# Cross-attention and gated FFN, one core: x of batch 0 on two queues, softmax denominators in column halves, shifts ahead of the output product, one gelu moved up

## The chip, the cores and the metric

One core of one Trainium2 chip runs the whole kernel. The metric is the device time of one execution in microseconds (us), the median of several executions. A profiled execution gives the span from the first to the last instruction and every instruction's start and length.

## What is computed

```python
x = x + xattn(layernorm(x), ctx)      # x [2, 512, 128], ctx [2, 32, 96], 16 heads of 8
x = x + ffn(layernorm(x))

# xattn: q = x Wq' + bq; k, v = ctx Wk' + bk, ctx Wv' + bv; softmax(q k' / sqrt(8)) v; then Wo, bo
# ffn:   xn = rmsnorm(x) * norm_scale; logits = xn wg + bg; the best 4 of 16 experts, softmax gates
#        h = xn w1[e] + b1[e]; a = min(h_even, 7); b = clip(h_odd, -7, 7)
#        y = (a * sigmoid(1.702 a) * (b + 1)) w2[e] + b2[e]; the sum of y over experts by gate
```

All 16 experts are computed for all tokens; a gate of zero takes out those not chosen.

## The kernel before

Tokens are in four tiles t of 128 for each batch b. The work is five instruction streams written out by hand, one per engine (SyncE, GpSimd, VectorE, ScalarE, TensorE), which meet at semaphores. An engine runs its stream in the order written, so each `wait_ge` also holds up everything behind it. There is no planner: the order of the calls at the end of each stream (lines 384 to 441 GpSimd, 663 to 740 VectorE, 843 to 910 ScalarE, 1138 to 1236 TensorE) is the schedule.

**Loading.** SyncE issues x of batch 0 (L279), x of batch 1 (L280), then small tables; ScalarE issues the context `cx` (L745) and the table `pk` (identity, Wq, masks; L746). SyncE then waits for ctx, pk and x of batch 0 before it issues the expert weights (L285 to L298).

**Attention.** `NORM_STEPS` are the units of normalisation: step 0 is tiles 0 and 1 of batch 0, step 1 tiles 2 and 3, step 2 all of batch 1. VectorE takes `moments` (L449) and `variances` (L455, L457), GpSimd the power -1/2 (`power`, L334), VectorE then writes `xl` (`normalise`, L463). TensorE transposes (`project`, L933), multiplies by Wq (`queries`, L943) and by block-diagonal keys (`scores`, L952), with ScalarE copies between (L756, L761). The 16 heads are 4 groups g; one bank of PSUM holds the scores of one group for 512 tokens. VectorE takes a block maximum (`maximum`, L487); GpSimd spreads it over a diagonal (`spread_maximum`, L342; VectorE does one, L493); TensorE subtracts it as a matmul (`shift`, L964); ScalarE takes the exponential into `pr` (L772). `SHIFTS` is the order of the groups: 0, 1, 3, 2, then batch 1's 4 to 7. `denominator` (L973) and `values` (L980) multiply `pr` by ones and by V with a 32-column weight for each group. VectorE turns the denominators round (`invert`, L500, L502) and multiplies (`divide`, L509, L515). `add_x` (L993) puts x plus bias into the bank in which `combine` (L1002) adds the product with Wo. GpSimd's `add_bias` (L352) adds bo to x, batch by batch. `warm_up` (L919) is TensorE work with no use but to keep it busy.

**Second norm and router.** `moments_2` and `variances_2` (L534, L540, L544), GpSimd's `power_12` (L366), VectorE's `renormalise` (L556), TensorE's `transpose_xn` (L1015), ScalarE's `high_part` (`xh`, L797), VectorE's `low_part` (L565), then logits (L1038, L1045) and VectorE's `choose`, `find` and `weigh` (L573 to L620). ScalarE's `keep_x1` (L766) copies the residual out of PSUM and `high_half` (L803) rounds expert weights; GpSimd's `split` (L360) takes the remainder. `b1p` and `lmb` (L407, L408) are small GpSimd bias tables that the FFN needs.

**FFN.** Step n is expert n % 16 of batch n // 16, 32 in all. TensorE's `up(n)` is an odd half and an even half of three matmuls each (L1094, L1095, L1098), `down(n)` follows three steps later (L1134). ScalarE's `activate(n)` is the gelu of the even half (L823), and the even half of step n + 2 waits for it, since they share a bank; for the steps in `ON_SCALAR` (6 and 7 among them, 5 not) ScalarE also clips the odd half (L832, L835). VectorE forms `pg` (L640, L644) and `sg` (L654). Batch 1's second norm is worked in between: VectorE's statistics, GpSimd's power and products (L366, L431, L433), ScalarE's `renormalise_1` (L788), called as `renormalise_1(0, 2)`, `step(5)`, `renormalise_1(2, T)`, `step(6)`; then `transpose_xn(2)` and `high_part(2)`.

Of the kernel before, what the change touches and what calls it, by code (L numbers as in the profile page):

```python
# [50 lines left out]
WARM = (9, 3)  # L51
# [40 lines left out]
def build(nc, x, first, later, ctx, rows, b2, w1, w2, b1, out):  # L92
    gate_rows = nc.dram_tensor("gate_rows", (E, B, N), FP32).ap()
    st = ExitStack()
    with st:
# [107 lines left out]
        DEN = [bank[2], bank[6]]  # L203
        OV = [bank[3], bank[1]]
        WO = [[bank[4], bank[2]], [bank[1], bank[1]]]
# [13 lines left out]
        x_in = [sem(f"x_in{b}") for b in range(B)]  # L219
# [58 lines left out]
        def _(sp):  # L278
            sp.dma_start(x_sb[:, 0], x[0].rearrange("(p t) c -> p t c", t=T)).then_inc(x_in[0], 16)  # L279
            sp.dma_start(x_sb[:, 1], x[1].rearrange("(p t) c -> p t c", t=T)).then_inc(x_in[1], 16)  # L280
# [6 lines left out]
            sp.wait_ge(x_in[0], 16)  # L287
            for q in range(QUADS):
# [35 lines left out]
        def _(pool):  # L324
# [22 lines left out]
            def add_bias(b):  # L347
                if b:
                    pool.wait_ge(xl1_made, T)
                else:  # L350
                    pool.wait_ge(xl_made, T)
                nc.gpsimd.tensor_tensor(x_sb[:, b], x_sb[:, b],  # L352
                                        row_sb[:, 0:D].unsqueeze(1).to_broadcast([P, T, D]),
                                        ALU.add).then_inc(xb_made, 1)
# [34 lines left out]
            nc.gpsimd.tensor_tensor(pick[:], ident[:, GH:GH + E], ident[:, GL:GL + E], ALU.add).then_inc(pick_made, 1)  # L389
            power(2)  # L390
            spread_maximum(0)
# [4 lines left out]
            pool.wait_ge(rows_in, 32)  # L396
            add_bias(0)
# [7 lines left out]
            power_12(0)  # L405
            pool.wait_ge(b1_in, 16)
            nc.gpsimd.tensor_scalar(b1p[:], b1_sb[:, E:2 * E], 1.0, None, ALU.add).then_inc(b1p_made, 1)  # L407
            nc.gpsimd.tensor_scalar(lmb[:], b1_sb[:, E:2 * E], -1.0, LIMIT, ALU.mult, ALU.add).then_inc(lmb_made, 1)  # L408
            power_12(1)
            for e in range(4):  # L410
                split(e)
            add_bias(1)
# [32 lines left out]
        def _(dve):  # L445
            def moments(b, lo, hi):
                dve.wait_ge(x_in[b], 16)
                for t in range(lo, hi):
                    nc.vector.bn_stats(stats[:, b, t], x_sb[:, b, t]).then_inc(stats_made, 1)  # L449
# [48 lines left out]
            def invert(b):  # L498
                dve.wait_ge(den_psum, b + 1)
                nc.vector.transpose(den[:], DEN[b][:]).then_inc(den_made, 1)  # L500
                dve.wait_ge(den_made, b + 1)
# [15 lines left out]
            def residual_1():  # L517
                dve.wait_ge(wo_psum, len(NORM_STEPS))
                dve.wait_ge(xb_made, B)
# [148 lines left out]
            moments(1, 0, 2)  # L668
            normalise(0)
            normalise(1)  # L670
            moments(1, 2, 4)
# [16 lines left out]
            renormalise(0)  # L688
            base_variances(0)
            renormalise(1)  # L690
# [53 lines left out]
        def _(act):  # L744
            act.dma_start(cx[:], ctx).then_inc(ctx_in, 16)  # L745
            act.dma_start(pk[:], first).then_inc(pk_in, 16)  # L746
# [107 lines left out]
            for e in range(3):  # L854
                high_half(e)
            exponential(4)
            high_half(3)
            exponential(5)
            for e in range(4, 7):
                high_half(e)  # L860
            exponential(6)
            keep_x1(0)
            exponential(7)
            keep_x1(1)
            high_half(7)
            high_half(8)
# [16 lines left out]
            for n in range(2, 5):  # L883
                step(n)
            renormalise_1(0, 2)
            step(5)
# [28 lines left out]
        def _(pe):  # L915
# [51 lines left out]
            def denominator(b, g):  # L967
                if b == 0:
                    pe.wait_ge(keys_made, 1)
                pe.wait_ge(pr_made, G if b else max(2, SHIFTS.index(g) + 1))  # L970
                if b:
                    pe.wait_ge(pr_made, B * G)
                inst = nc.tensor.matmul(DEN[b][g * GD:(g + 1) * GD, :], KEYS[:].rearrange("p j d -> p (j d)"),  # L973
                                        pr[:, b, g], start=True, stop=True)
                if g == SHIFTS[G - 1 + b * G] - b * G:
                    inst.then_inc(den_psum, 1)

            def values(b, g):
                pe.wait_ge(pr_made, B * G if b else max(2, SHIFTS.index(g) + 1))
# [5 lines left out]
            def add_x(i):  # L985

                _, lo, hi = NORM_STEPS[i]
# [294 lines left out]
```

## Time and profile before

| | |
|---|---|
| median of 3 executions | 112.60 us (112.23 to 112.64) |
| the profiled execution, its own time | 112.34 us |
| its span, first to last instruction | 110.5 us |
| mean granted TensorE clock | 0.998 |
| busy: TensorE, VectorE, ScalarE, GpSimd | 93%, 83%, 52%, 36% |

Between the span and the execution's own time lie 1.84 us of launch and end. In the rows below PE is TensorE's matmuls, PEld its weight loads, DVE VectorE, ACT ScalarE, POOL GpSimd, SP SyncE; a q behind a name is the engine's queue. A row of the timeline merges neighbours of one kind; its x is their number. What stands in square brackets is how long the engine sat idle before, and what ended that.

### The profile page before, as it was taken

The page shows a single profiled execution, that of the slowest core. Times are in us where ns is not written, and L with a number is a line of the kernel's source. Part 1 is how long each engine was busy: PE and PEld are TensorE (multiplying, and loading weights), DVE is VectorE, ACT ScalarE, POOL GpSimd, SP SyncE. Part 2 cuts the span into 40 slices and gives each one's busy share as a digit, 9 for nine tenths or more (in the row PEclk, how much of TensorE's full clock was granted, in tenths as well). Part 3 has the DMA queues.
Part 4 walks back from the last instruction along what each step waited for, and adds up shares of the span by engine and source line. Part 5 has one row for each costly group of instructions (what it writes and reads, how often), then busy time and mean ns, then how long its engine had stood idle before and what let it go on. Part 6 is the DMA issues. An engine that isn't in the chain of part 4 may idle for free.

```text
span 110.5 us, 1505 instructions
## 1 busy us (share of the span) xinstructions
PE 103.2 (93%) x422; PEld 64.8 (59%) x423; DVE 91.2 (83%) x220; ACT 57.6 (52%) x108; POOL 40.0 (36%) x61
## 2 busy tenths in 40 slices
PE   5989999799999999699999999999999999999980
PEld 2544433647574866378576666666667666666640
DVE  0597987967999999458999999988987888788871
ACT  4223775957979560995499644228622442224300
POOL 1162999699669919980280000004000000000000
PEclk9999999999999999999999999999999999999999
DMA  2869993000001898602200007998363220000002
GB/s 65 296 176 274 236 351 116 3 6 0 0 0 32 254 297 277 185 22 95 95 0 3 0 12 227 235 271 277 100 191 138 99 81 0 0 0 0 0 0 95
DMA packets 8615, 12.46 MB, mean 113 GB/s; under 512 B 1104, under 2 KB 3968, under 8 KB 8608
## 3 DMA queue, kind: packets, MB, share of 16 engines
q1 hardware_dynamic: 8320, 12.06, 36.4%
q10 hardware_dynamic: 288, 0.32, 0.9%
q8 instruction: 3, 0.05, 0.2%
q14 instruction: 4, 0.03, 0.1%
HBM read 11.79 MB, written 0.59 MB: 112 GB/s over the span
## 4 chain that ended last, share of the span: by engine, by line
PE 55%; DVE 22%; ACT 9%; issue 6%; DMA 3%; POOL 2%; DVEq 0%; ACTq 0%; POOLq 0%
PE bank L1134 17%; PE bank L1095 8%; PE bank L1098 8%; PE bank L1094 8%; PE bank L973 3%; DVE pg L640 3%; DMA x_sb<-in_x 3%; PE bank L964 2%; DVE sg L654 2%; PE bank L952 2%; DVE pg L644 2%; DVE bt L627 2%; ACT ge L823 2%; PE bank L943 1%; ACT xh L797 1%
## 5 line engine op out<-in xcount | busy, mean ns | idle before, releaser
L823 ACT ACTIVATE ge<-bank,b_sb 128x512 f32<-128x512 f32 x32 | 21.8, 685 | 27.3 <-PE bank L1098 27.3
L1094 PE MATMUL bank<-xh,w1h 128*128 128x512 f32 x64 | 34.4, 537 | 1.0 <-ACT ge L823 1.0
L1134 PE MATMUL bank<-sg,w_sb 128*128 128x512 f32 x62 | 31.5, 595 | 0.1
L1098 PE MATMUL bank<-xlo,w1h 128*128 128x512 f32 x64 | 25.4, 397 | 0.0
L1095 PE MATMUL bank<-xh,w1l 128*128 128x512 f32 x64 | 25.3, 396 | 0.0
L654 DVE SCALAR_TENSOR_TENSOR sg<-ge,pg 128x512 f32<-128x512 f32 x31 | 22.2, 717 | 1.2 <-ACT ge L823 1.0
L627 DVE TENSOR_SCALAR bt<-bank,b1p 128x512 f32<-128x512 f32 x24 | 18.0, 750 | 4.4 <-PE bank L1098 4.4
L1094 PEld LDWEIGHTS bank<-xh,w1h 128*128 128x128 f32 x64 | 12.1, 189 | 8.8 <-DVE bt L627 3.1
L1095 PEld LDWEIGHTS bank<-xh,w1l 128*128 128x128 f32 x64 | 12.1, 189 | 6.5 <-issue 4.8
L644 DVE SCALAR_TENSOR_TENSOR pg<-bt,gates 128x512 f32<-128x512 f32 x23 | 15.8, 687 | 0.0
L1134 PEld LDWEIGHTS bank<-sg,w_sb 128*128 128x128 f32 x62 | 11.5, 188 | 4.3 <-issue 1.4
L1098 PEld LDWEIGHTS bank<-xlo,w1h 128*128 128x128 f32 x64 | 12.0, 188 | 2.9
L360 POOL TENSOR_TENSOR w1l<-w_sb,w1h 128x256 fp32r<-128x256 f32 x16 | 12.5, 813 | 1.9 <-DVE gate L620 1.9
L342 POOL TENSOR_TENSOR mxd<-mx,pk 128x512 fp32r<-128x512 f32 x7 | 7.6, 1118 | 2.4 <-DVE mx L487 2.4
L441 POOL TENSOR_TENSOR o_sb<-sum,baseT 128x512 f32<-128x512 f32 x1 | 1.3, 1278 | 18.2 <-ACT sum L903 18.2
L919 PE MATMUL bank<-warm 128*128 128x512 bf16 x18 | 6.4, 481 | 1.2 <-DVE warm L663 1.2
L640 DVE SCALAR_TENSOR_TENSOR pg<-bt,gates 128x512 f32<-128x512 f32 x6 | 4.1, 688 | 2.5 <-ACT bt L835 2.5
L835 ACT ACTIVATE bt<-bt,two_l 128x512 f32<-128x512 f32 x8 | 5.8, 726 | 0.3
L772 ACT ACTIVATE pr<-bank 128x512 f32<-128x512 f32 x8 | 4.6, 600 | 2.4 <-PE bank L964 2.3
L832 ACT ACTIVATE bt<-bank,lmb 128x512 f32<-128x512 f32 x8 | 5.4, 680 | 0.7 <-PE bank L1098 0.7
L803 ACT CAST w1h<-w_sb 128x256 fp32r<-128x256 f32 x16 | 5.6, 412 | 0.0
L487 DVE TRANSPOSE_TENSOR_REDUCE mx<-bank 128x16 f32<-128x512 f32 x8 | 5.0, 685 | 0.6 <-PE bank L952 0.6
(121 smaller groups left out, 121.3 us busy)
## 6 DMA issues: line engine op xcount, KB each, us to landing
gates<-gate_rows SPq DMA_DIRECT2D x29, 256.0 KB, 4.2
w_sb<-in_w SPq DMA_DIRECT2D x4, 512.0 KB, 6.4
w_sb<-in_w SPq DMA_DIRECT2D x4, 256.0 KB, 6.7
x_sb<-in_x SPq DMA_DIRECT2D x2, 256.0 KB, 3.5
out<-o_sb SPq DMA_DIRECT2D x1, 256.0 KB, 3.5
out<-o_sb SPq DMA_DIRECT2D x2, 128.0 KB, 1.8
cx<-in_ctx ACTq DMA_DIRECT2D x1, 160.0 KB, 3.4
pk<-in_first ACTq DMA_DIRECT2D x1, 148.5 KB, 4.0
```

The costliest lines, as they stand in the source:

```text
L342: nc.gpsimd.tensor_tensor(mxd[:, g].rearrange("p (n t) -> p n t", t=SQ), mx[:, b, g].unsqueeze(2).to_broadcast([P, NB, SQ]), par("token_ma ...
L360: nc.gpsimd.tensor_tensor(w1_of(w1l, e), w1_of(w1_sb, e), w1_of(w1h, e).bitcast(FP32), ALU.subtract).then_inc(w1l_made, 1)
L627: nc.vector.tensor_scalar(bt[n % NS][:], HB[n % 2][:], b1p[:, n % E:n % E + 1], LIMIT + 1.0, ALU.add, ALU.min).then_inc(bt_made, 1)
L640: nc.vector.scalar_tensor_tensor(pg[n % 2][:], bt[n % NS][:], 1.0 - LIMIT, weights[:], ALU.add, ALU.mult).then_inc(pg_made, 1)
L644: nc.vector.scalar_tensor_tensor(pg[n % 2][:], bt[n % NS][:], 1.0 - LIMIT, weights[:], ALU.max, ALU.mult).then_inc(pg_made, 1)
L654: nc.vector.scalar_tensor_tensor(sg[n % NS][:], ge[n % NS][:], GELU_AT_LIMIT, pg[n % 2][:], ALU.min, ALU.mult).then_inc(sg_made, 1)
L823: nc.scalar.activation(ge[n % NS][:], HA[n % 2][:], ACT.Gelu_apprx_sigmoid, bias=b1_sb[:, n % E:n % E + 1]).then_inc(ge_made, 1)
L919: nc.tensor.matmul(bank[at][:], warm[:, 0:P], warm[:], start=True, stop=True)
L1094: nc.tensor.matmul(dst[:], high, xh[:, b], start=True, stop=False)
L1095: nc.tensor.matmul(dst[:], low, xh[:, b], start=False, stop=False)
L1098: nc.tensor.matmul(dst[:], high, xlo[:, b], start=False, stop=True).then_inc(done, 1)
L1134: nc.tensor.matmul(ACC[b][:], w2_sb[:, e], sg[n % NS][:], start=False, stop=last, skip_group_check=True).then_inc(down_done, 1)
```

## The change

ScalarE issues tiles 2 and 3 of batch 0's x as its first transfer, ahead of `cx`; SyncE issues tiles 0 and 1, then `pk`, then x of batch 1. VectorE scales batch 0 before it looks at batch 1. GpSimd adds the bias to x in three steps (`NORM_STEPS`), two of them ahead of the spreads. TensorE's stream is reordered between batch 0's last shift and the second transposes: `add_x(0)` first, the denominators of batch 0 in two column halves in two banks, both shifts 6 and 7 ahead of the product they stood behind. Three fill-in matmuls go: two of the three between the value products and the first transposes, one of the two between the second norm's transposes. ScalarE casts four weights instead of three before batch 1's exponentials, and these then run as four in a row. Gelu 5 goes ahead of `renormalise_1(0, 2)`.

```diff
-WARM = (9, 3)
+WARM = (9, 1)
...
-        DEN = [bank[2], bank[6]]
-        OV = [bank[3], bank[1]]
-        WO = [[bank[4], bank[2]], [bank[1], bank[1]]]
+        FIRST_DEN = [bank[2], bank[5]]
+        DEN = bank[6]
+        OV = [bank[4], bank[1]]
+        WO = [[bank[3], bank[2]], [bank[1], bank[1]]]
...
-            sp.dma_start(x_sb[:, 0], x[0].rearrange("(p t) c -> p t c", t=T)).then_inc(x_in[0], 16)
-            sp.dma_start(x_sb[:, 1], x[1].rearrange("(p t) c -> p t c", t=T)).then_inc(x_in[1], 16)
+            sp.dma_start(x_sb[:, 0, 0:T // 2], x[0].rearrange("(p t) c -> p t c", t=T)[:, 0:T // 2]
+                         ).then_inc(x_in[0], 16)
+            sp.dma_start(pk[:], first).then_inc(pk_in, 16)
+            sp.dma_start(x_sb[:, 1], x[1].rearrange("(p t) c -> p t c", t=T)).then_inc(x_in[2], 16)
...
+            sp.wait_ge(x_in[1], 16)
...
-            def add_bias(b):
-                if b:
+            def add_bias(i):
+                b, lo, hi = NORM_STEPS[i]
+                if b == 0:
+                    pool.wait_ge(xl_made, hi)
+                else:
                     pool.wait_ge(xl1_made, T)
-                else:
-                    pool.wait_ge(xl_made, T)
-                nc.gpsimd.tensor_tensor(x_sb[:, b], x_sb[:, b],
+                nc.gpsimd.tensor_tensor(x_sb[:, b, lo:hi], x_sb[:, b, lo:hi],
...
+            pool.wait_ge(rows_in, 32)
+            add_bias(0)
             power(2)
+            pool.wait_ge(xl1_made, T)
+            add_bias(1)
             spread_maximum(0)
             spread_maximum(1)
             spread_maximum(2)
             spread_maximum(4)
             spread_maximum(5)
-            pool.wait_ge(rows_in, 32)
-            add_bias(0)
             spread_maximum(6)
             spread_maximum(7)
...
             power_12(0)
+            power_12(1)
             pool.wait_ge(b1_in, 16)
...
-            power_12(1)
...
-            add_bias(1)
+            add_bias(2)
...
             def invert(b):
-                dve.wait_ge(den_psum, b + 1)
-                nc.vector.transpose(den[:], DEN[b][:]).then_inc(den_made, 1)
-                dve.wait_ge(den_made, b + 1)
+                if b:
+                    dve.wait_ge(den_psum, 3)
+                    nc.vector.transpose(den[:], DEN[:]).then_inc(den_made, 1)
+                    dve.wait_ge(den_made, 3)
+                else:
+                    for i, cols in enumerate(HALVES):
+                        dve.wait_ge(den_psum, i + 1)
+                        nc.vector.transpose(den[:, cols], FIRST_DEN[i][:, cols]).then_inc(den_made, 1)
+                    dve.wait_ge(den_made, 2)
...
-            moments(1, 0, 2)
             normalise(0)
             normalise(1)
-            moments(1, 2, 4)
+            moments(1, 0, 4)
...
             renormalise(0)
+            renormalise(1)
             base_variances(0)
-            renormalise(1)
...
+            act.dma_start(x_sb[:, 0, T // 2:T], x[0].rearrange("(p t) c -> p t c", t=T)[:, T // 2:T]
+                          ).then_inc(x_in[1], 16)
             act.dma_start(cx[:], ctx).then_inc(ctx_in, 16)
-            act.dma_start(pk[:], first).then_inc(pk_in, 16)
...
-            for e in range(3):
+            for e in range(4):
                 high_half(e)
             exponential(4)
-            high_half(3)
             exponential(5)
-            for e in range(4, 7):
+            exponential(6)
+            exponential(7)
+            keep_x1(0)
+            high_half(4)
+            keep_x1(1)
+            for e in range(5, 9):
                 high_half(e)
-            exponential(6)
-            keep_x1(0)
-            exponential(7)
-            keep_x1(1)
-            high_half(7)
-            high_half(8)
             high_part(0)
...
-            for n in range(2, 5):
+            for n in range(2, 6):
                 step(n)
             renormalise_1(0, 2)
-            step(5)
             renormalise_1(2, T)
...
+            def first_denominator(g, i):
+                pe.wait_ge(keys_made, 1)
+                pe.wait_ge(pr_made, max(3 if i else 2, SHIFTS.index(g) + 1))
+                inst = nc.tensor.matmul(FIRST_DEN[i][g * GD:(g + 1) * GD, HALVES[i]],
+                                        KEYS[:].rearrange("p j d -> p (j d)"), pr[:, 0, g, HALVES[i]],
+                                        start=True, stop=True)
+                if g == SHIFTS[G - 1]:
+                    inst.then_inc(den_psum, 1)
...
             def values(b, g):
-                pe.wait_ge(pr_made, B * G if b else max(2, SHIFTS.index(g) + 1))
+                pe.wait_ge(pr_made, B * G if b else G)
...
             def add_x(i):
...
+                pe.wait_ge(xb_made, i + 1)
                 if i == 0:
-                    pe.wait_ge(xb_made, 1)
-                    pe.wait_ge(pr_made, G)
-                else:
-                    pe.wait_ge(den_made, 1)
+                    pe.wait_ge(pr_made, 2)
+                else:
+                    pe.wait_ge(den_made, 2)
...
-            for g in SHIFTS[0:G]:
-                denominator(0, g)
-            shift(4)
+            add_x(0)
+            for i in range(2):
+                for g in SHIFTS[0:G - 1]:
+                    first_denominator(g, i)
+            for i in range(2):
+                first_denominator(SHIFTS[G - 1], i)
             for g in SHIFTS[0:G]:
                 values(0, g)
+            shift(4)
             shift(5)
-            add_x(0)
             add_x(1)
+            shift(6)
             combine(0)
-            shift(6)
+            shift(7)
             combine(1)
-            shift(7)
             for g in range(G):
-                denominator(1, g)
+                denominator(g)
             transpose_xn(0)
+            pe.wait_ge(oT_made, 2)
+            warm_up(1, 4)
             pe.wait_ge(x1_kept, 1)
-            warm_up(2, 4)
-            pe.wait_ge(oT_made, 2)
             transpose_xn(1)
```

## Rows read from the trace of the kernel before

**Rows 1.** Windows by stage: length, busy of each engine (instructions), granted clock, DMA share, GB/s.

```profile
0.00:26.39 26.39, 23.31 (x113) 11.81 (x115) 19.08 (x65) 14.86 (x36) 17.52 (x32) 1.00 0.54 159
...
31.20:44.10 12.90, 12.71 (x55) 8.69 (x54) 12.55 (x29) 7.56 (x14) 10.02 (x16) 1.00 0.60 182
44.10:61.50 17.40, 16.41 (x66) 10.91 (x64) 13.54 (x40) 14.06 (x25) 8.23 (x9) 1.00 0.19 65
61.50:106.70 45.20, 45.18 (x165) 29.99 (x166) 40.20 (x64) 17.00 (x28) 1.28 (x1) 1.00 0.34 100
```

**Rows 2.** The chain that ended last: start us, us, what.

```profile
0.72 3.23 DMA x_sb<-in_x
...
19.23 0.86 PE bank L993 x4
...
22.31 1.39 PE bank L973 x8
```

**Rows 3.** Transfers: times to landing of x, the issue of cx.

```profile
DMA to landing us min/median/max: 3.2/3.5/3.8
...
cx<-in_ctx ACTq DMA_DIRECT2D x1, 160.0 KB, 3.4
```

**Rows 4.** Windows of the transfers, columns as in rows 1: x with cx, and w2.

```profile
3.00:3.50 0.50, 0.50 (x3) 0.16 (x2) 0.00 (x0) 0.00 (x0) 0.00 (x0) 1.00 1.08 402
...
8.50:9.25 0.75, 0.59 (x3) 0.10 (x1) 0.42 (x3) 0.68 (x2) 0.61 (x1) 1.00 1.17 300
```

**Rows 5.** Timeline to 13 us, VectorE, GpSimd and TensorE's scores.

```profile
6.00 1.12 DVE L463 TENSOR_SCALAR xl<-x_sb,mv,rstd 128x128 f32<-128x128 f32 x4
...
7.03 0.49 DVE L449 BATCH_NORM_STATS2 stats<-x_sb 128x6 f32<-128x128 f32 x2
...
9.15 1.12 DVE L463 TENSOR_SCALAR xl<-x_sb,mv,rstd 128x128 f32<-128x128 f32 x4 [0.33 <-POOL rstd L334]
10.52 2.51 DVE L487 TRANSPOSE_TENSOR_REDUCE mx<-bank 128x16 f32<-128x512 f32 x4 [0.25 <-PE bank L952]
...
5.04 1.44 POOL L334 TENSOR_TENSOR rstd<-ve,half 128x2 f32<-128x2 f32 x2 [4.00 <-DVE ve L457]
...
8.08 1.04 POOL L334 TENSOR_TENSOR rstd<-ve,half 128x4 f32<-128x4 f32 x1 [0.88 <-DVE ve L457]
...
9.32 1.14 PE L952 MATMUL bank<-qT,KBD 32*128 32x512 f32 x8 [0.23 <-ACT qT L761]
```

**Rows 6.** Timeline, GpSimd from 17 us: the bias and the tables.

```profile
17.04 1.28 POOL L352 TENSOR_TENSOR x_sb<-x_sb,row_sb 128x512 f32<-128x512 f32 x1
...
22.26 0.28 POOL L407 TENSOR_SCALAR b1p<-b_sb 128x16 f32<-128x16 f32 x1
...
22.91 0.73 POOL L366 TENSOR_TENSOR r<-v2b,half 128x2 f32<-128x2 f32 x1
```

**Rows 7.** Timeline 15 to 25 us: denominators, shift 4, exponential 7, second high part.

```profile
15.38 2.00 PE L973 MATMUL bank<-pr,KEYS 128*32 128x512 f32 x8
17.30 0.50 PE L964 MATMUL bank<-mxd,LESS 128*128 128x512 f32 x1
...
22.31 0.84 PE L973 MATMUL bank<-pr,KEYS 128*32 128x512 f32 x3 [0.84 <-ACT pr L772]
...
17.41 0.72 DVE L500 STREAM_TRANSPOSE den<-bank 128x512 f32<-128x512 f32 x1 [0.67 <-PE bank L973]
...
21.55 0.62 ACT L772 ACTIVATE pr<-bank 128x512 f32<-128x512 f32 x1
...
24.84 0.48 ACT L797 ACTIVATE xh<-bank,pk 128x256 fp32r<-128x256 f32 x1
```

**Rows 8.** Timeline from 44 us: ScalarE's renormalise_1 and gelu 5, TensorE's even half 7.

```profile
44.10 0.88 ACT L788 ACTIVATE xl<-x,nmr,r 128x128 f32<-128x128 f32 x2 [3.47 <-POOL nmr L433]
44.89 0.67 ACT L823 ACTIVATE ge<-bank,b_sb 128x512 f32<-128x512 f32 x1
...
45.61 0.50 PE L1094 MATMUL bank<-xh,w1h 128*128 128x512 f32 x1 [0.97 <-ACT ge L823]
```

**Rows 9.** Timeline, the first two runs of fill-in matmuls.

```profile
1.17 3.63 PE L919 MATMUL bank<-warm 128*128 128x512 bf16 x9 [1.17 <-DVE warm L663]
...
5.31 0.81 PE L919 MATMUL bank<-warm 128*128 128x512 bf16 x3
```

More of the change, by code:

```diff
@@ L218, in build @@
         pk2_in = sem("pk2_in")
-        x_in = [sem(f"x_in{b}") for b in range(B)]
+        x_in = [sem(f"x_in{i}") for i in range(3)]
         ctx_in = sem("ctx_in")
@@ L345, in spread_maximum @@
                                         ALU.mult).then_inc(mxd_pool, 1)
-            def add_bias(b):
-                if b:
+            def add_bias(i):
[3 more added lines that the diff above has]
+                else:
                     pool.wait_ge(xl1_made, T)
-                else:
-                    pool.wait_ge(xl_made, T)
-                nc.gpsimd.tensor_tensor(x_sb[:, b], x_sb[:, b],
-                                        row_sb[:, 0:D].unsqueeze(1).to_broadcast([P, T, D]),
+                nc.gpsimd.tensor_tensor(x_sb[:, b, lo:hi], x_sb[:, b, lo:hi],
+                                        row_sb[:, 0:D].unsqueeze(1).to_broadcast([P, hi - lo, D]),
                                         ALU.add).then_inc(xb_made, 1)
@@ L446, in moments @@
             def moments(b, lo, hi):
-                dve.wait_ge(x_in[b], 16)
+                dve.wait_ge(x_in[2 if b else lo * 2 // T], 16)
                 for t in range(lo, hi):
@@ L518, in residual_1 @@
                 dve.wait_ge(wo_psum, len(NORM_STEPS))
-                dve.wait_ge(xb_made, B)
+                dve.wait_ge(xb_made, len(NORM_STEPS))
                 nc.vector.tensor_tensor(x1[:, 1], WO[1][0][:].rearrange("p (t c) -> p t c", c=D), x_sb[:, 1],
@@ L965, in shift, with denominator @@
                                  skip_group_check=True).then_inc(shifted_psum, 1)
[L967 to L975, printed above, removed]
+            def first_denominator(g, i):
[6 more added lines that the diff above has]
+                    inst.then_inc(den_psum, 1)
+            def denominator(g):
+                pe.wait_ge(pr_made, B * G)
+                inst = nc.tensor.matmul(DEN[g * GD:(g + 1) * GD, :], KEYS[:].rearrange("p j d -> p (j d)"),
+                                        pr[:, 1, g], start=True, stop=True)
+                if g == G - 1:
                     inst.then_inc(den_psum, 1)
             def values(b, g):
-                pe.wait_ge(pr_made, B * G if b else max(2, SHIFTS.index(g) + 1))
+                pe.wait_ge(pr_made, B * G if b else G)
                 inst = nc.tensor.matmul(OV[b][g * GD:(g + 1) * GD, :], VBD[:, b, g].rearrange("p j d -> p (j d)"),
@@ L1073, in spread_gates @@
                 else:
-                    pe.wait_ge(den_made, 2)
+                    pe.wait_ge(den_made, 3)
                 nc.tensor.matmul(GB[e][:], pick[:, e:e + 1].to_broadcast([P, P]), gX[:, 0], start=True,
```

## The prediction

> **What bounds the kernel now.** I read the windows by stage first. Up to 26.39 us TensorE is busy for 23.31 of 26.39 us, yet part of that is fill-in work: no engine is full, so a chain of waits sets the pace. From 61.50 to 106.70 us it is busy for 45.18 of 45.20 us, and nothing in the change touches that stretch. Between them, 31.20 to 44.10 us has TensorE at 12.71 of 12.90 and 44.10 to 61.50 us at 16.41 of 17.40, so one stall of about a microsecond lies there [rows 1]. What the change can give must come from the head and from that one stall; whatever it gives is then carried to the end, since all later work is queued behind semaphores and the expert weights have long landed.
>
> The chain of waits says what the head waits for. It opens with 3.23 us of the transfer of x; later it runs through TensorE's own order, as in the 0.86 us of `add_x` that stand in front of the output product [rows 2].
>
> **x earlier.** x of batch 0 (256 KB) lands after 3.2 us, at 3.95; `cx` was issued beside it on the other queue and lands after 3.4 [rows 3]. So the two share the transfer engines. While they do, 402 GB/s flow [rows 4]. With `cx` behind x, some 140 KB leave the way: 0.35 us at 402 GB/s. Against that stand shorter runs, 1 KB instead of 2 KB; with w2's 512-byte runs the stretch still moves 300 GB/s [rows 4]. At that lower rate the 256 KB take 0.85 us where about 396 KB now take 0.98 us, a gain of only 0.13. The ends are 0 (the number of packets decides, and it stays the same) and 0.6 us (all of x at twice its present share). I take 0.35, nearer to the measured joint rate. `cx` then lands some 0.3 us later, near 4.45. The value products need it; they and the one remaining fill-in matmul end near 5.7, ahead of the first transposes near 5.9. `pk` moves from ScalarE's queue to SyncE's, ahead of x of batch 1. It lands earlier than now, and x of batch 1 still lands before its statistics are wanted, since those move back.
>
> The Trainium skill ("DMA: Bandwidth & Descriptors", Specifications) has transfers at line rate from 512 bytes upward, by which 1 KB runs cost nothing. By that rule the gain stays 0.35 and the sum below 110.84. The row speaks against it, since w2's 512-byte runs reach 300 of 402 GB/s; with the row's rate for 1 KB runs too, the sum would be 111.06. The same page ("Issuing engines are not separate DMA queues") says that issuing on two engines saves only sequencer time. By that, the split is worth nothing by itself, only the place of `cx` counts, and the end of 0.6 falls away.
>
> **Scaling at once.** Batch 0's four scalings now start at 6.00, after two statistics of batch 1, while the first power is done at 5.76. The other two wait for the second power, which ends at 6.48 in any order (1.44 us for the two) [rows 5]. So the first pair starts 0.2 us sooner and the second pair gains nothing: no gain at the scores. The price comes after: two of batch 1's four statistics are no longer done early, which puts 0.4 us into VectorE's work between 7.03 and batch 1's variances. GpSimd's power (1.04 us) and batch 1's scalings (9.15, 1.12 us) move back by 0.4 against the x landing. VectorE then comes to the first maximum at about 10.6 less 0.35, where the scores are ready at 10.46 less 0.35. So 0.1 is lost and the maxima gain 0.25 us [rows 5].
>
> **The bias.** GpSimd adds it over 512 columns in 1.28 us, between the spreads of batch 1 [rows 6]. Halved, it is 0.65 us each. The first half goes into GpSimd's idle 0.88 us ahead of `power(2)` [rows 5] and costs nothing there; if the bias rows landed late, `power(2)` would be behind it. The second half waits for batch 1's scalings, then ends at nearly the moment at which the first maximum is out: at most 0.1 us. In return the spreads of groups 6 and 7 are ready 1.28 us sooner relative to the rest.
>
> **Denominators in halves.** The last of the eight matmuls starts after exponential 2 and the whole ends at 17.38; VectorE's turn takes 0.72 us from 17.41 [rows 7]. In halves there are 16 matmuls of half length, 12 of them for the three groups that come before the last. `add_x(0)` (half of 0.86 us) now stands in front of them, partly where TensorE waits for exponentials. I place the last group's first half at its end near 16.85 and the second near 17.3. Two turns of about 0.45 us then end 0.1 to 0.2 us sooner, beyond the 0.25, than the single one. The count of dispatched matmuls is the cost: shift 4, now at 17.30 [rows 7], comes after the values, near 18.0, and exponential 4 with it.
>
> **Shifts ahead of the product.** Now exponential 7 starts at 21.55 [rows 7], because its shift is behind both parts of the output product. After the change shifts 5 and 6 follow at 18.2 and 18.9. `combine(0)` needs VectorE's product, which is out at 19.3, and shift 7 follows at 19.75. Exponential 7 is then at about 20.3, 1.25 us sooner. Batch 1's denominators, behind which the second norm's transposes are queued on TensorE, take 1.39 us from 22.31 [rows 2]; they end at 22.4 instead of 23.7. On the other branch, the statistics of x1 come 0.5 us sooner, as `add_x` no longer stands before `combine(0)`. GpSimd's second power follows the first without the two tables (0.28 us and another of like length, from 22.26; the power at 22.91 [rows 6]) and starts near 21.9, 1.0 sooner. The second transposes then end near 23.8. ScalarE is late next: from exponential 7 it has two copies and five casts before the first high part, about 2.8 us (each 0.33 to 0.5), which gives 23.1, and the second high part near 23.85 instead of 24.84 [rows 7]. So the head gains 0.95 to 1.0 us at that row; I take 0.95. Without the earlier x it would be 0.6.
>
> After this point I find no time that is fixed from outside: `split` on GpSimd has 0.4 us of the gain, but its first four results are wanted more than 0.5 us after they are made.
>
> **Gelu 5.** ScalarE idles for 3.47 us until 44.10, waiting for GpSimd's products, with gelu 5's input ready; that gelu runs at 44.89, 0.67 us long, between the two pairs of `renormalise_1`. TensorE idles for it, 0.97 us, until 45.61 [rows 8]. Moved up, it runs in that idle time at no cost. TensorE's even half 7 then follows its odd half, and the next thing it lacks is ScalarE's part of step 6. That comes sooner by gelu 5's slot, 0.57 us (its 0.67 less the overlap of neighbours). So of TensorE's 0.97 us, 0.55 is gained and the rest reappears at odd half 8. Ends: 0 if VectorE proves full here, 1.1 if nothing new stops TensorE.
>
> **Sum.** 112.34 - 0.95 - 0.55 = 110.84 us against the profiled execution. That execution is 0.26 us below the median shown, 112.60, so I say 111.1 for a median.
>
> **The rivals.**
> 1. *x lands no earlier.* Packets, not bytes, decide. For it: w2's short runs at 300 against 402 GB/s [rows 4]. Against it: 1 KB lies between the two. The head gives 0.6: 111.45. Chance 0.20.
> 2. *The gelu's gain is covered.* VectorE (13.54 of 17.40 us busy) or ScalarE (14.06) binds from 48 us [rows 1], and TensorE meets the same wait a step later. Against it: VectorE idles at its waits for ScalarE there. 111.65. Chance 0.10.
> 3. *The head's gain ends in a new wait.* The second bias half on GpSimd, sixteen dispatches and five casts each take a few tenths, the maxima come no sooner, and only the gelu and 0.2 us are left: 111.85 to 112.3. Chance 0.09.
> 4. *TensorE's clock falls, and the kernel is slower.* The first nine fill-in matmuls take 3.63 us, 0.43 from start to start; the next three follow each other at 0.22 [rows 9]. So TensorE began at 1.2 GHz and rose to 2.4 with that work, while the granted clock reads 1.00 in both [rows 1]. With two fewer after the value products, it might fall back just before the transposes. Then queries (0.43 to 0.86 twice) and scores (1.14 to 2.2, twice) [rows 5] add about 2.5 us: 113.6. It decides if it holds for more than 1.5 us of TensorE work on the path. Against it: the gap that opens is 0.2 to 0.4 us. TensorE came out of a longer one, 0.84 us before 22.31, at full pace: the eight denominators took 1.39 us there [rows 2, 7]. The Trainium skill ("TensorE: Matmul & The Clock Gate", Part 1) has the same half-rate state for an engine idle for long; its rule makes this rival less likely, not more. Chance 0.05.
>
> The change could also fail to do what it says: if `rows_in` were late, GpSimd would hold `power(2)`. That is in rival 3.
>
> **How the numbers follow.** The forecast keeps 0.56, and it is 111.1. The range 110.4 to 111.9 takes in the upper ends (x 0.25 more, the gelu 0.45 more) and rivals 1 and 2, and leaves out rival 4 and most of 3. A measurement of this kernel can tell about 0.5% (0.56 us) from no change. The forecast, rivals 1 and 2 lie below 112.04, as does a fifth of rival 3: faster 0.88. The rest of 3 is no change: 0.07. Rival 4 is slower: 0.05.
>
> **What would show it.** x's landing at 3.6, not 3.95; batch 1's scalings at about 9.2, the first maximum near 10.3; reciprocal 0.4 us sooner; exponential 7 at 20.3; the second high part at 23.9; gelu 5 before 42 less the head's gain, and no ScalarE wait in front of even half 7, but a shorter one at odd half 8. Wrong would be: x at 3.95 (rival 1), an odd half 8 as late as before relative to the head (rival 2), a high part later than 24.4 (rival 3), scores that take 2 us (rival 4).

## The result, and the profile after

The changed kernel takes 111.34 us (median of 4, 111.09 to 111.77) against 112.62 for the kernel before (median of 4). The ratio is 0.9888, with a 95% interval of 0.9861 to 0.9916. That is 1.28 us or 1.1% faster, where the prediction had 1.5 us, and the time lies inside the predicted range. The profiled execution takes 111.11 us against 112.34, so 1.23 us less. The ratios below leave out one execution, of e9, that took 112.0 us, over 1.5% above the fastest of its kernel.

The windows of the changed kernel are cut at the same events as those of [rows 1]: the first logits sum, the first gates, the first `renormalise_1`, the down product at which batch 1 goes in (columns: length, busy of PE, PEld, DVE, ACT, POOL, granted clock, DMA share, GB/s).

```profile
0.00:25.04 25.04, 22.31 (x118) 12.06 (x120) 19.67 (x65) 14.74 (x36) 16.98 (x32) 1.00 0.56 168
25.04:30.54 5.50, 4.97 (x27) 3.04 (x26) 5.12 (x25) 4.21 (x7) 3.63 (x6) 1.00 0.00 0
30.54:43.44 12.90, 12.71 (x54) 8.68 (x53) 12.55 (x28) 8.10 (x14) 10.03 (x16) 1.00 0.58 187
43.44:60.27 16.83, 16.39 (x67) 11.01 (x65) 13.80 (x40) 13.43 (x24) 8.54 (x9) 1.00 0.21 64
60.27:105.50 45.23, 45.23 (x165) 29.96 (x166) 40.17 (x64) 16.96 (x28) 1.28 (x1) 1.00 0.33 100
```

The second window of the kernel before, which belongs to [rows 1]:

```profile
26.39:31.20 4.81, 4.81 (x27) 3.00 (x26) 4.43 (x25) 4.08 (x7) 2.96 (x6) 1.00 0.00 0
```

Read down the lengths. The first stage went from 26.39 to 25.04 us: 1.35 gained, more than the 0.95 predicted. The next, the router from logits to gates, went from 4.81 to 5.50: 0.69 lost. The third is the same to the hundredth, 12.90. The fourth went from 17.40 to 16.83: 0.57 gained. The last, in which TensorE is full, stays (45.20 and 45.23). So 1.35 - 0.69 + 0.57 = 1.23, the whole difference.

The head of the changed kernel on VectorE (timeline: start us, us, engine, line, operation, what it writes and reads, idle before). These lines answer to [rows 5].

```profile
3.26 0.49 DVE L456 BATCH_NORM_STATS2 stats<-x_sb 128x6 f32<-128x128 f32 x2 [2.14 <-DMA x_sb<-in_x]
...
5.06 1.33 DVE L470 TENSOR_SCALAR xl<-x_sb,mv,rstd 128x128 f32<-128x128 f32 x4
...
8.80 1.11 DVE L470 TENSOR_SCALAR xl<-x_sb,mv,rstd 128x128 f32<-128x128 f32 x4 [0.33 <-POOL rstd L338]
10.08 1.31 DVE L494 TRANSPOSE_TENSOR_REDUCE mx<-bank 128x16 f32<-128x512 f32 x2 [0.17 <-PE bank L962]
```

The first half of x is there at 3.23, where the whole of it came at 3.95: 0.72 sooner. The second half lands at 3.40 (ScalarE issues it at 0.72, and it takes 2.7 us, below), so all of x is 0.55 sooner; 0.35 was predicted. The first statistics need only the first half, and the second half is there before VectorE comes to it at 4.07. The first maximum gains only 0.44, 10.08 against 10.52, because it waits for the scores (its 0.17 us of idle time ended by L962), and those were held up by TensorE's own first work:

```profile
1.18 4.02 PE L929 MATMUL bank<-warm 128*128 128x512 bf16 x9 [1.18 <-DVE warm L676]
4.99 0.53 PE L1156 MATMUL bank<-cx 97*128 97x64 f32 x2
5.31 0.83 PE L1160 MATMUL bank<-cx,ctx 97*128 97x128 f32 x4
5.97 0.38 PE L929 MATMUL bank<-warm 128*128 128x512 bf16 x1
6.20 0.60 PE L943 MATMUL bank<-pk,xl 128*128 128x128 f32 x4
```

The transposes (6.20) start right behind the fill-in matmul and run back to back, though the first scaled tile was done at 5.41: they no longer wait for x. Compare [rows 9]: there nine fill-ins took 3.63 us, here 4.02.

The transfers, which answer to [rows 3] (issue, size, us to landing):

```profile
cx<-in_ctx ACTq DMA_DIRECT2D x1, 160.0 KB, 3.3
...
x_sb<-in_x ACTq DMA_DIRECT2D x1, 128.0 KB, 2.7
x_sb<-in_x SPq DMA_DIRECT2D x1, 128.0 KB, 2.5
```

Then the middle, on ScalarE, answering to [rows 7]. Exponential 7 is the one at 20.03 (21.55 before), the second high part the one at 23.50 (24.84 before), and ScalarE has no idle time between them (two copies and two casts are left out):

```profile
20.03 0.60 ACT L785 ACTIVATE pr<-bank 128x512 f32<-128x512 f32 x1 [0.16 <-PE bank L974]
...
21.42 1.32 ACT L816 CAST w1h<-w_sb 128x256 fp32r<-128x256 f32 x4
22.75 0.47 ACT L810 ACTIVATE xh<-bank,pk 128x256 fp32r<-128x256 f32 x1
...
23.50 0.47 ACT L810 ACTIVATE xh<-bank,pk 128x256 fp32r<-128x256 f32 x1
```

And the place where 0.69 us went, VectorE and GpSimd together from 25 us:

```profile
25.56 0.41 DVE L592 MAX8 top<-lg 128x8 f32<-128x16 f32 x4
25.68 1.31 POOL L357 TENSOR_TENSOR x_sb<-x_sb,row_sb 128x512 f32<-128x512 f32 x1
26.00 1.02 DVE L594 TENSOR_TENSOR td<-top 128x16 f32<-128x16 f32 x1
```

and the same two instructions in the kernel before:

```profile
26.36 1.30 POOL L352 TENSOR_TENSOR x_sb<-x_sb,row_sb 128x512 f32<-128x512 f32 x1
27.35 0.34 DVE L581 TENSOR_TENSOR td<-top 128x16 f32<-128x16 f32 x1
```

`td`, a subtraction of 16 columns, takes 1.02 us. It ends at 27.02, and GpSimd's bias of batch 1 (`add_bias`, L357) at 26.99. The four `MAX8` beside the same bias take 0.16 to 0.18 us each, as in e1, where no bias runs beside them. In the kernel before, the same subtraction began at 27.35, when the bias was nearly through (26.36 to 27.66), and took 0.34. GpSimd came to its bias 0.68 us sooner, VectorE to its subtraction 1.35 sooner. There it had 0.31 us of the bias to wait for, here 0.99.

Last, ScalarE and TensorE at gelu 5, to set beside [rows 8]:

```profile
43.44 1.65 ACT L801 ACTIVATE xl<-x,nmr,r 128x128 f32<-128x128 f32 x4 [2.56 <-POOL nmr L440]
45.00 0.67 ACT L836 ACTIVATE ge<-bank,b_sb 128x512 f32<-128x512 f32 x1
45.57 0.67 ACT L845 ACTIVATE bt<-bank,lmb 128x512 f32<-128x512 f32 x1
```

```profile
42.87 0.63 PE L1109 MATMUL bank<-xh,w1h 128*128 128x512 f32 x1
...
43.81 0.39 PE L1109 MATMUL bank<-xh,w1h 128*128 128x512 f32 x1
...
46.38 0.47 PE L1109 MATMUL bank<-xh,w1h 128*128 128x512 f32 x1 [0.42 <-POOL w1l L365]
```

Odd halves 7 and 8 in the kernel before:

```profile
43.52 0.65 PE L1094 MATMUL bank<-xh,w1h 128*128 128x512 f32 x1
...
47.62 0.48 PE L1094 MATMUL bank<-xh,w1h 128*128 128x512 f32 x1
```

Even half 7 (43.81) follows odd half 7 (42.87) with no gap; before they were 2.08 us apart. Odd half 8 (46.38) now has a wait of 0.42 in front. The view names GpSimd's split, whose result for that expert was long there. ScalarE's clip of step 6 ended at 46.24, 0.14 us before it, and fits; before, the clip ended at 47.48 and the half started as long after it. From odd half 7 to odd half 8 are 3.51 us, 4.10 before.

### The profile page after: what moved, and what is told of

It is laid out like the page before. It is cut to its first block, busy times and chain, and to the rows that moved or that the text cites. A ratio compares the mean times of both kernels' runs of the same rounds, so it can differ in the third digit from the quotient of the medians.

```text
span 109.3 us, 1521 instructions
## 1 busy us (share of the span) xinstructions
PE 102.4 (94%) x427; PEld 65.1 (60%) x428; DVE 92.7 (85%) x221; ACT 57.4 (53%) x108; POOL 40.5 (37%) x62
## 2 busy tenths in 40 slices
DMA packets 8759, 12.46 MB, mean 114 GB/s; under 512 B 1120, under 2 KB 4240, under 8 KB 8752
## 4 chain that ended last, share of the span: by engine, by line
PE 70%; DVE 13%; POOL 5%; ACT 5%; issue 4%; DVEq 0%; POOLq 0%; ACTq 0%
PE bank L1149 21%; PE bank L1109 11%; PE bank L1110 10%; PE bank L1113 10%; PE bank L929 4%; POOL w1l L365 3%; PE bank L974 3%; PE bank L962 2%; DVE pg L653 2%; ACT w1h L816 2%; PE bank L953 2%; POOL r L371 1%; PE bank L980 1%; PE bank L1008 1%; PE bank L995 1%
```

## The experiments

Two theories stood at the start. **A**: the bias on GpSimd keeps any VectorE instruction with two inputs in SBUF (the on-chip memory of both engines) waiting, and that is what took back part of the head's gain. **B**: the subtraction is slow for another reason, or its loss would come back at the next wait. Added later, **C**: TensorE's own first work (fill-ins, key and value products) sets the first transposes. Each edit is against the changed kernel unless said otherwise.

**e1, the bias behind the first gates.**

```diff
-            add_bias(2)
...
             pool.wait_ge(gate_made, 1)
+            add_bias(2)
```

> The changed kernel with GpSimd's bias of batch 1 placed behind the wait for the first gates. Theory A (the bias, two SBUF inputs, 1.31 us, keeps VectorE's td subtraction waiting; 1.02 us there against 0.18): td takes 0.18 to 0.2, the first gates are made 0.6 us sooner after the logits than in the changed kernel, the profiled execution is about 0.6 shorter than the changed kernel's (near 110.5), ratio to before near 0.983. Theory B (td is slow for another reason, or the loss comes back at a wait further on): td still over 0.5, or gates sooner but the same end, ratio 0.989.

110.59 us, ratio 0.9817 (0.9796 to 0.9839). The two windows of VectorE and GpSimd:

```profile
26.31 0.18 DVE L594 TENSOR_TENSOR td<-top 128x16 f32<-128x16 f32 x1
...
27.32 0.70 DVE L603 TENSOR_TENSOR oh<-pk,idf 128x256 f32<-128x256 f32 x1
...
28.35 0.17 DVE L617 TENSOR_TENSOR gk<-te,tr 128x16 f32<-128x16 f32 x1
```

```profile
27.29 0.45 POOL L425 TENSOR_TENSOR b2x<-b_sb,b2x 16x128 fp32r<-16x128 f32 x1
30.26 1.28 POOL L357 TENSOR_TENSOR x_sb<-x_sb,row_sb 128x512 f32<-128x512 f32 x1 [2.52 <-issue]
```

`td` is back at 0.18. From the start of the first logits sum to the start of the last gate product are 4.55 us instead of 5.27. Three parts make up the 0.72: `td` takes 0.84 less; VectorE's cast `idf` takes 0.17 instead of 0.30, as GpSimd's MEMSET no longer runs beside it; and `oh`, two SBUF inputs, takes 0.70 instead of 0.45 beside GpSimd's two-input `b2x`. Not all 0.72 reach the end: from gates to odd half 7 are 12.75 instead of 12.56 us. The splits behind the bias now run beside later VectorE work: one product `pg` takes 1.22 us instead of 0.68, one `sg` 0.72 instead of 1.11. In the profiled executions the end is 0.19 sooner (110.92 against 111.11), not the 0.6 expected, with x 0.15 later and TensorE's first work 0.17 later by chance. Theory A stands. Of B one thing is left: 0.19 of the 0.72 came back by odd half 7.

**e2, the bias one step earlier than that.**

```diff
-            add_bias(2)
...
+            add_bias(2)
             pool.wait_ge(gate_made, 1)
```

> The changed kernel with the same bias placed one step earlier than in e1, ahead of the wait for the gates, so that it starts near 28 us while VectorE works out the gates. Theory A: td takes 0.2, but one of the gate products with two SBUF inputs (gk 0.18 or og 0.42 in the changed kernel) waits in its place, by 0.5 to 1 us; the end is no better than the changed kernel's by more than 0.3. Theory B: gk and og keep their 0.18 and 0.42, and the end is as in e1.

One execution, 110.75 us.

```profile
25.78 0.17 DVE L594 TENSOR_TENSOR td<-top 128x16 f32<-128x16 f32 x1
...
27.82 0.85 DVE L617 TENSOR_TENSOR gk<-te,tr 128x16 f32<-128x16 f32 x1
```

```profile
27.29 1.35 POOL L357 TENSOR_TENSOR x_sb<-x_sb,row_sb 128x512 f32<-128x512 f32 x1
```

The collision went along with the bias: `td` takes 0.17, `gk` 0.85, ending at 28.67 where the bias ends at 28.64. Logits sum to gates is 5.21 us, almost no gain on 5.27. What this execution gains on the changed kernel lies ahead: its first logits sum comes 0.22 us sooner, with TensorE's first work done sooner. That `td` is slow for another reason is out.

**e3, gelu 5 alone, on the kernel before.**

```diff
-            for n in range(2, 5):
+            for n in range(2, 6):
                 step(n)
             renormalise_1(0, 2)
-            step(5)
```

> The kernel before with gelu 5 alone moved ahead of both pairs of renormalise_1. By the prediction: even half 7 follows its odd half, odd half 8 comes 0.55 to 0.6 sooner (47.05 instead of 47.62), the end 0.55 sooner, ratio 0.995. Rival (covered): odd half 8 sooner, but VectorE or ScalarE holds TensorE later and the end is the same, ratio 1.000.

112.00 us, ratio 0.9953 (0.9933 to 0.9972), so 0.53 us less. Odd half 7 to odd half 8 is 3.52 us (4.10 before), and odd half 8 comes at 47.15, 0.47 sooner with a head 0.11 later. As predicted; rival 2 is out.

**e4, the first transfers as before**, in place of the two halves and of `pk` on SyncE (the lines that these replace, and the waits, are not shown).

```diff
+            sp.dma_start(x_sb[:, 0], x[0].rearrange("(p t) c -> p t c", t=T)).then_inc(x_in[0], 16)
             sp.dma_start(x_sb[:, 1], x[1].rearrange("(p t) c -> p t c", t=T)).then_inc(x_in[2], 16)
...
             act.dma_start(cx[:], ctx).then_inc(ctx_in, 16)
+            act.dma_start(pk[:], first).then_inc(pk_in, 16)
```

> The changed kernel with the first transfers as before (x of batch 0 whole on SyncE, cx then pk on ScalarE). The transfers' own theory: x lands at 3.95 instead of 3.23, the first maximum at 10.5 to 10.6 instead of 10.08, and the end 0.45 to 0.5 later than the changed kernel's: ratio 0.993. Rival (x was not what the head waits for; the fill-in and value products are): first maximum within 0.15 of 10.08, ratio 0.989.

111.81 us, ratio 0.9930 (0.9908 to 0.9952).

```profile
4.29 0.49 DVE L453 BATCH_NORM_STATS2 stats<-x_sb 128x6 f32<-128x128 f32 x2 [3.18 <-DMA x_sb<-in_x]
...
9.84 1.12 DVE L467 TENSOR_SCALAR xl<-x_sb,mv,rstd 128x128 f32<-128x128 f32 x4 [0.33 <-POOL rstd L335]
10.87 1.31 DVE L491 TRANSPOSE_TENSOR_REDUCE mx<-bank 128x16 f32<-128x512 f32 x2
```

x was later than expected (first statistics at 4.29), so the maximum too; the ratio is the one forecast. The earlier x is thus worth 0.47 us of the end by this ratio and the changed kernel's first, 0.8 by its second (e12). The last two lines follow each other without idle time: here VectorE's own queue sets the first maximum, 6.57 us after the first statistics (6.54 before the change).

**e5 and e6, the fill-in matmuls.**

```diff
-WARM = (9, 1)
+WARM = (9, 3)      (e5)
+WARM = (7, 1)      (e6)
```

> The changed kernel with the two removed fill-in matmuls put back ahead of the first transposes. If TensorE's own queue, and no longer x, sets the first transposes (theory C): they start 0.4 later than in the changed kernel (6.20 there), the first maximum comes 0.3 to 0.45 later than 10.08, the end 0.3 to 0.4 later, ratio near 0.992. Prediction's view (they had slack of 0.2): at most 0.2 later.

> The changed kernel with seven fill-in matmuls instead of nine before the key products. Theory C: the key products start when cx lands (4.4) and not at 4.99, the first transposes near 5.6 to 5.9, the first maximum 0.2 to 0.3 earlier, ratio near 0.986. Rival (clock): the two that go are what raises the clock, matmuls after 5 us are still at the lower level (0.43 a 512-column one), queries and scores take double and the end is 1 us or more later.

e5: 111.82 us, ratio 0.9900 (0.9865 to 0.9935), with executions from 111.00 to 112.18. e6: 110.97 us, ratio 0.9845 (0.9829 to 0.9861), from 110.83 to 111.20. The context's transfer and TensorE in the profiled execution of e5:

```profile
cx<-in_ctx ACTq DMA_DIRECT2D x1, 160.0 KB, 4.0
...
1.17 4.02 PE L929 MATMUL bank<-warm 128*128 128x512 bf16 x9 [1.17 <-DVE warm L676]
5.24 0.69 PE L1156 MATMUL bank<-cx 97*128 97x64 f32 x2
5.72 1.10 PE L1160 MATMUL bank<-cx,ctx 97*128 97x128 f32 x4
6.66 0.81 PE L929 MATMUL bank<-warm 128*128 128x512 bf16 x3
7.31 0.60 PE L943 MATMUL bank<-pk,xl 128*128 128x128 f32 x4
```

The transposes start 1.1 us later than in the changed kernel, of which 0.43 is the two fill-ins. Another 0.25 is the context, which took 4.0 us to land here against 3.3, so that the key products start at 5.24 and not at 4.99. The last 0.44 is the clock: from the first key product to the fill-in behind the value products are 1.42 us here and 0.98 there, and a spacing of 0.22 for 512 columns is first seen from 6.66. So at the end e5 says little of the fill-ins alone. In e6 the first maximum is 6.58 us after the first statistics, the value that VectorE's own queue gives. Theory C holds in the profiles where the clock rises late. Removing two more fill-ins costs nothing; that it gains is not shown, as the changed kernel measured again (e12, 0.9859) is within e6's interval.

**e7, whole denominators.**

```diff
-            for i in range(2):
-                for g in SHIFTS[0:G - 1]:
-                    first_denominator(g, i)
-            for i in range(2):
-                first_denominator(SHIFTS[G - 1], i)
+            for g in SHIFTS[0:G]:
+                first_denominator(g)
```

Here `first_denominator(g)` writes all 512 columns into one bank, and `invert(0)` turns them in one instruction.

> The changed kernel with batch 0's denominators whole again (one bank, one turn on VectorE). By the prediction's term: the reciprocal starts 0.1 to 0.2 later against exponential 2 than in the changed kernel, and the second high part 0.1 to 0.2 later, ratio near 0.990. Rival: the halves do more, 0.3 or over.

111.42 us, ratio 0.9893 (0.9871 to 0.9915). From the first maximum to the second high part are 13.69 us, 13.42 in the changed kernel: the halves give 0.27. At the end nothing of it shows against the changed kernel's first ratio (0.9888), and 0.3% against its second.

**e8 and e10, shifts 6 and 7 behind the combines**, e8 on the changed kernel, e10 on e1.

```diff
-            shift(6)
             combine(0)
-            shift(7)
+            shift(6)
             combine(1)
+            shift(7)
```

> The changed kernel with shift 6 behind combine(0) and shift 7 behind combine(1) again. By the prediction: exponential 7 moves from 20.03 to about 20.8, batch 1's denominators and the transposes behind them with it, the second high part 0.5 or more later, ratio near 0.994. Rival (the gain came from the bias and the powers, TensorE has room): the second high part within 0.2, ratio 0.989.

> e1 with shifts 6 and 7 behind the combines again. Theory A says that this order was worth nothing in e8 only because GpSimd's bias took it back at td. Without that collision the 0.5 at the second high part must reach the end: second high part 13.9 after the first maximum instead of 13.4, gates 4.55 after the logits sum, end 0.5 later than e1, ratio 0.986 to 0.987. Rival (the order is hidden by something else as well): ratio as e1's, 0.982.

e8: 111.25 us, ratio 0.9881 (0.9856 to 0.9905). e10: 111.01 us, ratio 0.9858 (0.9828 to 0.9887). Counted from the first maximum, exponential 7 is 0.76 and 0.81 later, and the second high part 0.50 and 0.56 later (13.92 and 13.97 us). Yet e8, forecast near 0.994, ends where the changed kernel ends. Its `td` shows why:

```profile
26.43 0.42 DVE L594 TENSOR_TENSOR td<-top 128x16 f32<-128x16 f32 x1
```

```profile
25.53 1.29 POOL L357 TENSOR_TENSOR x_sb<-x_sb,row_sb 128x512 f32<-128x512 f32 x1
```

VectorE comes later to `td`, waits 0.42 instead of 1.02, and logits to gates is 4.69 us instead of 5.27. e12, the changed kernel with a first maximum as early as e8's, shows it without a difference in the head: its first logits sum comes 0.57 us before e8's (24.90 and 25.47), and the gates are ready at the same moment (30.39 and 30.38). Half a microsecond won or lost ahead of this point is given back at it. In e10 the bias is out of the way, and against e1's 0.9817 the order costs 0.4%, as forecast; the intervals overlap. `td` still takes 0.34 us in e10, beside another instruction of GpSimd, a cast:

```profile
26.68 0.34 DVE L594 TENSOR_TENSOR td<-top 128x16 f32<-128x16 f32 x1
26.70 0.29 POOL L423 CAST b2x<-b_sb 128x128 fp32r<-128x128 f32 x1
```

**e11, the two tables between the powers again, on e1.**

```diff
             power_12(0)
-            power_12(1)
             pool.wait_ge(b1_in, 16)
...
+            power_12(1)
```

> e1 with the two bias tables between GpSimd's two powers again. By the prediction's term the second power starts 0.5 to 0.6 later and the second high part 0.4 to 0.5 later, so the end 0.4 later than e1, ratio 0.985 to 0.986. Rival (ScalarE's casts set the second high part, and have room): under 0.2 later, ratio 0.982 to 0.983.

111.48 us, ratio 0.9911 (0.9879 to 0.9942), 0.9% above e1. GpSimd, then ScalarE's high parts, which now have TensorE's transposes to wait for:

```profile
21.04 0.71 POOL L371 TENSOR_TENSOR r<-v2b,half 128x2 f32<-128x2 f32 x1 [1.69 <-DVE v2b L557]
...
22.37 0.73 POOL L371 TENSOR_TENSOR r<-v2b,half 128x2 f32<-128x2 f32 x1
```

```profile
23.00 0.47 ACT L810 ACTIVATE xh<-bank,pk 128x256 fp32r<-128x256 f32 x1
...
24.29 0.47 ACT L810 ACTIVATE xh<-bank,pk 128x256 fp32r<-128x256 f32 x1 [0.53 <-PE bank L1030]
```

Against the first maximum the second high part is 0.55 later (13.96 us), where 0.4 to 0.5 was forecast. That part of the 0.9% is shown. The other 0.4% is not explained; in the profiled executions e11 is 0.37 us behind e1 (111.29 and 110.92).

**e9, both repairs: e1 with `WARM = (7, 1)`.**

> Both repairs together: the changed kernel with the bias of batch 1 behind the first gates (e1) and seven fill-in matmuls (e6). If the collision on GpSimd's bias and the fill-in queue are separate costs, they add: the first maximum 6.58 after the first statistics, gates 4.55 after the first logits sum, 0.2 to 0.3 below e1, ratio 0.978 to 0.981. Rival: the earlier head meets another late result, ratio as e1's, 0.982 or more.

**e12, the changed kernel again beside it.**

> The changed kernel once more, on the same chip as e9 to e11, for the comparison: ratio 0.987 to 0.990, td near 1.0 us, gates 5.2 to 5.3 after the logits sum; the first maximum 6.58 to 6.9 after the first statistics, by when TensorE's clock rises.

e9: 110.53 us, ratio 0.9822 (0.9795 to 0.9849). e12: 110.91 us, ratio 0.9859 (0.9834 to 0.9884). The profiled executions take 110.37 and 110.89 us. e9 has 6.58 us to the first maximum although the clock rose late, and 4.55 us from logits to gates. Both distances are the ones forecast, but the ratio missed the 0.978 to 0.981 given for them: by time e9 can't be told from e1. Both have the lowest ratios of all, 0.6 to 0.7% under the changed kernel's first measurement and 0.4% under e12, where the intervals overlap. So the moved bias is worth 0.4 to 0.7% at the end by the medians, and no closer figure is shown.

## Why the prediction came out as it did

- **x earlier**: the term was mis-sized. 0.35 was predicted for the landing of all of x; the changed kernel has 0.55 for that, inside the end of 0.6. The first statistics gain 0.72 (3.26 against 3.98), because they wait for the first half only, which the prediction did not count. Over eleven profiles with x split the later half lands at 3.38 to 3.77 and the first statistics start at 3.22 to 3.61; in three without, x lands at 3.96 to 4.27 and they start at 3.98 to 4.29. The number of packets did not stay the same, as the prediction has it for its lower end: it went from 8,615 to 8,759, and x landed sooner all the same, so rival 1 is out. What gives the 0.20 beyond 0.35 stays open: no run has the split on one queue. The rule of the Trainium skill ("DMA: Bandwidth & Descriptors", Specifications) that transfers have the full rate from 512 bytes fits the measured 0.55 better than the row's 300 GB/s, by which the gain was 0.13. Its other rule, that a second issuing engine saves only sequencer time, was not put to the test.
- **Scaling at once**: 0.1 predicted as lost on VectorE, 0.03 to 0.04 measured (6.57 and 6.58 against 6.54). What I had not sized is TensorE: with the clock low until past 5.3, its first work costs another 0.24 in the changed kernel. I had taken it to end near 5.7 and the transposes to start near 5.9; with x at 3.23 they could have started near 5.5, and they started at 6.20.
- **The bias in halves**: at most 0.1 predicted, nothing measured; the second half ends at 10.72, before the first maximum does.
- **Halves of denominators**: 0.1 to 0.2 predicted, 0.27 measured.
- **The order of the shifts and of the powers**: exponential 7 predicted at 20.3, at 20.03. From first maximum to second high part 0.91 was gained, where the prediction had 0.7 (its 0.95 less the 0.25 at the maximum). Undone alone, the order costs 0.50 and the powers 0.55; with the halves' 0.27 that is more than the 0.91 gained from first maximum to high part. These are branches that join: each one alone holds the rest up.
- **"After this point I find no time that is fixed from outside"**: this is the step that failed. I asked of GpSimd's queue only when its results are wanted, and it has slack there. I didn't ask what VectorE runs beside it. The bias of batch 1 kept `td` waiting, 1.02 us instead of 0.34, and cost 0.68 us of the head's 1.35.
- **Gelu 5**: 0.55 predicted, 0.57 to 0.59 in the trace, 0.53 by e3, with the new wait at odd half 8 that was named.
- **Sum**: 1.50 predicted. Measured 1.35 - 0.69 + 0.57 = 1.23. Two errors, a head 0.4 too small and a router stage 0.7 too good, partly cancel, so that the sum came out this close is in part luck.
- **Rivals**: rival 3 came nearest in kind, a new wait behind the head, though not at any place that it named. Rival 4's clock did move, but its price here was 0.24 us and not 2.5: it rose late and did not fall.

## What to carry to other kernels

When an engine's stage is pulled forward, also line up what the neighbouring engine runs at that moment: the long GpSimd bias cost 0.16 us where it stood (`td` 0.34 instead of 0.18) and 0.84 one step away. Judge an edit by the distance between two events, not by the end alone: e8 seemed worth nothing, because a later collision gave back what it lost. Compare the length of an instruction with that of the same one in another run: a collision shows as busy time, not as a wait. Fill-in work that keeps TensorE busy belongs where no data is waited for behind it; once x came sooner, the fill-ins themselves were in the way in the profiles where the clock rose late and x was early.

## What the runs showed of the hardware

**A VectorE instruction with two SBUF inputs waits for a GpSimd instruction that reads SBUF.** `td` took 0.17 or 0.18 us beside a MEMSET, which reads nothing (e1, e2, e9). Beside the bias it took 1.02, 0.99, 0.42 or 0.34 us and each time ended 0.03 or 0.04 us after the bias. In e10 and e11 it took 0.34 and 0.30 and ended 0.03 us after GpSimd's cast, which has one input. `MAX8`, with one input, was not slowed by the bias. Which of the two waits goes by which came first: in the changed kernel `oh` starts before `b2x`, takes 0.45, and `b2x` takes 0.51; in e1 `b2x` is first and takes 0.45, and `oh` takes 0.70. The Trainium skill ("SBUF — State Buffer", section "Who interferes with whom") says that a VectorE instruction with two SBUF inputs contends with a GpSimd instruction that reads SBUF and not with one that only writes it, that the shared ports are an exclusive lock, and that the order of issue decides who is blocked. These traces agree: 0.18 beside a MEMSET, 1.02 beside the bias. By that rule the collision could have been foreseen, down to which of VectorE's instructions it would hit.

**Some VectorE instructions with one input wait too.** The cast `idf` took 0.30 us where GpSimd's MEMSET ran beside it, in the kernel before and in the changed one, and ended 0.03 us after it; in e1, e2, e9, e10 and e11, with no MEMSET beside it, it took 0.17 or 0.18. `v2a`, 4 columns, took 0.69 us in the changed kernel, and ended 0.03 us after the GpSimd split beside it, against 0.16 before. Nothing here tests what sets these apart from `MAX8`.

**TensorE's clock rises at another moment from one profile to the next.** With the same nine fill-ins from 1.17 us, the spacing of 512 columns falls from 0.43 to 0.22 us (1.2 to 2.4 GHz) at about 4.4 us in the kernel before, e8 and e12, but after 5.3 in the changed kernel, and in e5 0.22 is first seen from 6.66. The granted clock reads 1.00 over the first 7.5 us of every profile, at both levels. Of the eight profiles with nine fill-ins, one behind the value products, and x split, four have the first maximum 6.57 to 6.58 us after the first statistics; the other four, with a late rise and an early x, have 6.81 to 7.11 (6.82 in the changed kernel, 6.57 in e12, which is the same kernel). With seven fill-ins it is 6.58 in both profiles, e6 with an early rise and e9 with a late one. The Trainium skill ("TensorE: Matmul & The Clock Gate", Part 1) says that the moment of the change differs from run to run of one kernel; these traces agree, with some 2 us between the earliest and the latest. It may be part of why executions of one kernel here differ by 0.7 us; that is not shown, as only one execution of each run has a trace.

**Matmuls on different column groups overlap.** In e7 the denominators of groups 0, 1 and 3, each a 32-column weight in columns of its own, start within 0.02 us of each other (15.53, 15.54, 15.54), and their second passes 0.45 us later. With the fourth group, whose first pass starts at 15.91 among them, all eight passes take 1.40 us.
